# Expert outputs summed, normalised, joined with the residual and scattered tile by tile, in place of a final pass over all tokens

### Which function is being tuned?

```python
x = x + _layernorm(_L0_attn_ref(_layernorm(x), Wq, Wk, Wv, Wo, Wg1, Wg2, bg2, g_norm_weight))
x = x + _layernorm(_L0_ffn_ref(_layernorm(x), router_w, router_b, gate_w, up_w, down_w))

def _L0_ffn_ref(x, router_w, router_b, gate_w, up_w, down_w):
    logits = jnp.einsum('bth,he->bte', x, router_w) + router_b
    topv, topi = jax.lax.top_k(logits, 2)
    gates = jax.nn.softmax(topv, axis=-1)
    def body(acc, inputs):            # once for each of the 8 experts
        e, gw, uw, dw = inputs
        w = jnp.sum(gates * (topi == e), axis=-1)
        h = silu(x @ gw.T) * (x @ uw.T)
        return acc + (h @ dw.T) * w[..., None], None
    ...
```

### What does the change do?

The final pass, `after_attention` and its loads are gone. Every row of `expert_rows` carries, besides gate and destination, the address of the same token's row at the other expert, and the attention output x1 (row width 130 becomes 259 floats). `expert_out` is laid out like `expert_rows`, is filled with zeros during attention, and gets each tile's `y` by a plain DMA. GpSimd gathers the partner rows of a tile; only the token's later expert finds them, the other gets an address beyond the bounds. VectorE adds them, takes mean and variance, finds the reciprocal root by three Newton steps from an integer first guess, normalises and adds x1; GpSimd scatters the result to `out`. This work of tile t-2 and t-1 is laid between the products of tile t. ScalarE's eviction of tile n stands behind the first two silus of tile n+1. Addresses of tiles come from a table.

```diff
-XW = HID + 2
+GATE, PART, GOAL, X1 = HID, HID + 1, HID + 2, HID + 3
+XW = X1 + HID
...
+            def x1_to_rows(i, rows, tiles, landed):
+
+                part = slice(tiles[0], tiles[-1] + 1)
+                sp.wait_ge(x1_ready, FIRST + i * NT + tiles[-1] + 1)
+                settle(sp)
+                for k in range(2):
+                    sp.dma_start(rows[:, k, part, X1:XW], x1[:, part, :]).then_inc(landed, 16)
...
+            def clear(i):
+                sp.dma_start(seq(ysv, i), zero_rows).then_inc(ys_zero, 16)
...
+            def save(t):
+
+                first = first_of(t, E * CAP - ROWS)
+                sp.wait_ge(y_ready, FIRST + t * 2 + 2)
+                settle(sp)
+                sp.dma_start(ys_dram[bass.ds(first, ROWS)].rearrange("(t p) h -> p t h", p=P), y[:])\
+                  .then_inc(y_saved, 16)
+
+            def load_late(t):
+
+                first = first_of(t, E * CAP - ROWS)
+                sp.wait_ge(done_ready, FIRST + t)
+                settle(sp)
+                sp.dma_start(late[:], rows_at(first, slice(GOAL, XW))).then_inc(late_in, 16)
+
+            sp.wait_ge(ys_zero, 16 * S)
+            sp.wait_ge(scattered, 16 * 2 * NT * S)
+            load_rows(0)
+            load_tail(0)
+            load_rows(1)
+            load_rows(2)
+            load_tail(1)
+            save(0)
+            with sp.Fori(0, rest + 1) as n:
+                load_late(n)
+                load_rows(n + 3)
+                load_tail(n + 2)
+                save(n + 1)
+            load_late(rest + 1)
+            load_late(rest + 2)
+            sp.wait_ge(meta_in, rest * 16 + 48)
...
+            def evict(t):
+
+                act.wait_ge(y_psum, t + 2)
+                act.wait_ge(tail_kept, t + 2)
+                act.wait_ge(y_saved, t * 16 + 1)
+                act.wait_ge(total_ready, t * 2 + 1)
                 for k in range(2):
                     a(y[:, k, :], pO[k][:, 0, :], ACT.Copy, scale=tail[:, k, 0:1]).then_inc(y_ready, 1)
 
+            early, late_half = range(FB // 2), range(FB // 2, FB)
+            silus(0, early)
+            silus(0, late_half)
+            next_rows(0)
+            with act.Fori(0, rest + 2) as n:
+                silus(n + 1, early)
+                evict(n)
+                silus(n + 1, late_half)
+                next_rows(n + 1)
+            evict(rest + 2)
...
+            def keep_tail(t):
+
+                if not at_start(t):
+                    for k in range(2):
+                        dve.wait_ge(partner_in[k], t * 16)
+                dve.wait_ge(y_ready, FIRST + t * 2)
+                dve.wait_ge(meta_in, t * 16 + 16)
                 v.tensor_copy(tail[:].bitcast(U32), tail_next[:].bitcast(U32)).then_inc(tail_kept, 1)
+
+            def add_partner(t):
+
+                dve.wait_ge(y_ready, FIRST + t * 2 + 2)
+                for k in range(2):
+                    dve.wait_ge(partner_in[k], t * 16 + 16)
+                    if not at_start(t):
+                        dve.wait_ge(f_norm, t * 2 - 1 + k)
+                    v.tensor_tensor(total_y[:, k, :], y[:, k, :], partner[:, k, :], ALU.add)\
+                        .then_inc(total_ready, 1)
+
+            def row_stats(t):
+                dve.wait_ge(total_ready, FIRST + t * 2 + 2)
+                settle(dve)
+                for k in range(2):
+                    v.bn_stats(fst[:, k, :], total_y[:, k, :]).then_inc(f_stat, 1)
+
+            def row_aggr(t):
+                dve.wait_ge(f_stat, t * 2 + 2)
+                settle(dve)
+                for k in range(2):
+                    v.bn_aggr(fmv[:, k, :], fst[:, k, :]).then_inc(f_aggr, 1)
+
+            def half_var(t):
+                dve.wait_ge(f_aggr, t * 2 + 2)
+                v.tensor_scalar(fve[:], fmv[:, :, 1], LN_EPS, None, ALU.add).then_inc(f_var, 1)
+                v.tensor_scalar(fvh[:], fmv[:, :, 1], LN_EPS, -0.5, ALU.add, ALU.mult).then_inc(f_var, 1)
+
+            def halve_bits(t):
+                dve.wait_ge(f_var, t * 2 + 1)
+                v.tensor_scalar(fbits[:], fve[:].bitcast(I32), 1, None, ALU.arith_shift_right).then_inc(f_bits, 1)
+
+            def first_guess(t):
+                dve.wait_ge(f_bits, t + 1)
+                v.tensor_scalar(frs[:, 0, :].bitcast(I32), fbits[:], -1.0, float(0x5F3759DF), ALU.mult, ALU.add)\
+                    .then_inc(f_guess, 1)
+
+            def residue(t, r):
+
+                dve.wait_ge(f_guess, t * (NEWTON + 1) + r + 1)
+                if r == 0:
+                    dve.wait_ge(f_var, t * 2 + 2)
+                for k in range(2):
+                    v.scalar_tensor_tensor(out=fres[:, r % 2, k:k + 1], in0=fvh[:, k:k + 1],
+                                           scalar=frs[:, r, k:k + 1], in1=frs[:, r, k:k + 1],
+                                           op0=ALU.mult, op1=ALU.mult).then_inc(f_res, 1)
+
+            def better_guess(t, r):
+                dve.wait_ge(f_res, (t * NEWTON + r) * 2 + 2)
+                v.scalar_tensor_tensor(out=frs[:, r + 1, :], in0=fres[:, r % 2, :], scalar=1.5, in1=frs[:, r, :],
+                                       op0=ALU.add, op1=ALU.mult).then_inc(f_guess, 1)
+
+            def normalise(t):
+                dve.wait_ge(f_guess, (t + 1) * (NEWTON + 1))
+                for k in range(2):
+                    v.tensor_scalar(normed[:, k, :], total_y[:, k, :], fmv[:, k, 0:1], frs[:, NEWTON, k:k + 1],
+                                    ALU.subtract, ALU.mult).then_inc(f_norm, 1)
+
+            def keep_goal(t):
+                dve.wait_ge(late_in, t * 16 + 16)
+                if not at_start(t):
+                    dve.wait_ge(done_out, t * 32)
+                v.tensor_copy(goal_i[:], late[:, :, 0:1].bitcast(U32)).then_inc(goal_kept, 1)
+
+            def add_x1(t):
+                dve.wait_ge(f_norm, t * 2 + 2)
+                v.tensor_tensor(done[:], normed[:], late[:, :, 1:1 + HID], ALU.add).then_inc(done_ready, 1)
+
+            def tile(t, m, n):
+
+                if n is not None:
+                    half_var(n)
+                    halve_bits(n)
+                    first_guess(n)
+                    residue(n, 0)
+                    better_guess(n, 0)
+                    residue(n, 1)
+                    better_guess(n, 1)
+                multiply(t, 0)
+                if n is not None:
+                    residue(n, 2)
+                    better_guess(n, 2)
+                    normalise(n)
+                    keep_goal(n)
+                    add_x1(n)
+                multiply(t, 1)
+                multiply(t, 2)
+                multiply(t, 3)
+                keep_tail(t)
+                if m is not None:
+                    add_partner(m)
+                    row_stats(m)
+                    row_aggr(m)
+
+            def finish(t):
+                half_var(t)
+                halve_bits(t)
+                first_guess(t)
+                for r in range(NEWTON):
+                    residue(t, r)
+                    better_guess(t, r)
+                normalise(t)
+                keep_goal(t)
+                add_x1(t)
+
+            tile(0, None, None)
+            tile(1, 0, None)
+            tile(2, 1, 0)
+            with dve.Fori(0, rest) as n:
...
+            def gather(t, k):
+
+                if k == 0:
+                    pool.wait_ge(tail_kept, FIRST + t + 1)
                     settle(pool)
+                    pool.wait_ge(y_saved, FIRST + t * 16)
                     settle(pool)
+                pool.wait_ge(total_ready, t * 2 + k if not at_start(t) else FIRST)
+                settle(pool)
+                g.indirect_dma_start(
+                    out=partner[:, k, :], in_=ys_dram, out_offset=None,
+                    in_offset=bass.IndirectOffsetOnAxis(ap=tail[:, k, 1:2].bitcast(U32), axis=0),
+                    bounds_check=E * CAP - 1, oob_is_err=False).then_inc(partner_in[k], 16)
+
+            def hand_out(t, k):
+
+                if k == 0:
+                    pool.wait_ge(done_ready, FIRST + t + 1)
+                    settle(pool)
+                    pool.wait_ge(goal_kept, t + 1)
+                    settle(pool)
+                g.indirect_dma_start(
+                    out=ov, in_=done[:, k, :], in_offset=None,
+                    out_offset=bass.IndirectOffsetOnAxis(ap=goal_i[:, k, :], axis=0),
+                    bounds_check=T - 1, oob_is_err=False).then_inc(done_out, 16)
+
+            def move(t, n):
+                if n is not None:
+                    for k in range(2):
+                        hand_out(n, k)
+                if t is not None:
+                    for k in range(2):
+                        gather(t, k)
+
+            move(0, None)
```

More of the change, by code:

```diff
@@ L52 @@
 C_PAD = C_GOAL + 8
[L53 to L57, removed]
+PAD_ROWS = 10
+TILES_MOST = 72
+NEWTON = 3
+C_TNUM = C_PAD + 2 * PAD_ROWS
+C_BG = C_TNUM + TILES_MOST + 1
 C_GN = C_BG + PAIRS
@@ L189, in build @@
```

(126 more changed lines are left out.)

243 lines of the change are left out of this document (70 added, 173 removed).

### What does the profiler show before the change?

The page is one execution under the profiler, slowest core; times in us unless marked ns, Lnnn a source line. Parts: engine busy times, 40 slices in busy tenths (PEclk is TensorE's granted clock), DMA queues, the critical chain, the costliest instruction groups (busy, mean ns, idle before and its releaser), DMA issues.

```text
span 1363.2 us, 27696 instructions
## 1 busy us (share of the span) xinstructions
PE 1254.7 (92%) x8062; PEld 1048.1 (77%) x8062; DVE 791.5 (58%) x2380; ACT 675.0 (50%) x1717; POOL 550.7 (40%) x671
## 2 busy tenths in 40 slices
PE   8999999989989999998999999948999999999975
PEld 5877868768778687786877968737889998998952
DVE  6666776767667676677666766752333333333317
ACT  4655646547465373654744646323344444443426
POOL 2244453443634445345354453242333333333326
PEclk9999999999999898999999999968999999999998
DMA  6001010010100101001011010033311111111154
GB/s 253 9 25 32 8 39 10 29 31 8 39 16 23 31 10 37 16 23 31 14 33 31 8 31 12 24 132 90 113 47 49 50 49 47 47 47 46 47 209 188
DMA packets 59674, 67.47 MB, mean 49 GB/s; under 512 B 6896, under 2 KB 49664, under 8 KB 59264
## 3 DMA queue, kind: packets, MB, share of 16 engines
q1 hardware_dynamic: 49872, 45.29, 10.3%
q0 software_dynamic: 8448, 17.45, 3.8%
q10 hardware_dynamic: 1328, 4.41, 1.1%
HBM read 37.98 MB, written 29.15 MB: 49 GB/s over the span
## 4 chain that ended last, share of the span: by engine, by line
PE 72%; DVE 10%; issue 7%; DMA 5%; ACT 3%; another core or an unknown queue 1%; POOL 1%; DVEq 1%; POOLq 0%; SPq 0%; ACTq 0%
PE pA L580 8%; PE pO L757 8%; PE pO L596 8%; PE pO L598 6%; PE pW L625 4%; PE pA L562 4%; PE pO L570 4%; PE pA L748 3%; PE pA L749 3%; PE pJ L748 3%; PE pJ L749 3%; PE pJ L562 3%; PE pT L608 3%; DVE kT L1089 2%; DMA expert_out<-y,tail 2%
## 5 line engine op out<-in xcount | busy, mean ns | idle before, releaser
L1577 POOL DMA_INDIRECT expert_out<-y,tail x136 | 130.6, 960 | 266.3 <-ACT y L1023 239.1
L596 PE MATMUL pO<-vJ,aT 128*128 128x128 f32 x1024 | 194.0, 279 | 0.0
L874 ACT ACTIVATE sq<-pO 128x512 f32<-128x512 f32 x128 | 75.8, 592 | 214.4 <-PE pO L596 171.3
L598 PE MATMUL pO<-S_mid,qT 128*128 128x128 f32 x896 | 173.2, 275 | 0.0
L596 PEld LDWEIGHTS pO<-vJ,aT 128*128 128x128 f32 x1024 | 153.8, 192 | 14.7 <-issue 13.2
L570 PEld LDWEIGHTS pO<-vJ,kJ 128*128 128x128 f32 x448 | 69.5, 202 | 102.1 <-issue 56.5
L1137 DVE TENSOR_REDUCE ss<-sq 128x8 f32<-128x512 f32 x128 | 86.5, 676 | 101.1 <-ACT sq L874 101.1
L1509 POOL DMA_INDIRECT expert_rows<-x1n,rowi x120 | 117.5, 979 | 63.8 <-issue 42.7
L598 PEld LDWEIGHTS pO<-S_mid,qT 128*128 128x128 f32 x896 | 136.0, 192 | 0.0
L757 PE MATMUL pO<-wdown_sb,vJ 128*128 128x128 f32 x1088 | 134.3, 277 | 0.0
L580 PE MATMUL pA<-qT,kT 128*128 128x256 f32 x512 | 132.9, 383 | 0.0
(11 more groups left out here) (239 smaller groups left out, 2601.1 us busy)
## 6 DMA issues: line engine op xcount, KB each, us to landing
xt<-expert_rows SPq DMA_DIRECT2D x69, 130.0 KB
xa<-x SPq DMA_DIRECT2D x16, 256.0 KB, 2.8
xr<-x SPq DMA_DIRECT2D x16, 256.0 KB, 2.9
after_attention<-x SPq DMA_DIRECT2D x16, 256.0 KB, 2.4
arena<-after_attention ACTq DMA_DIRECT2D x8, 512.0 KB
expert_rows<-zeros SPq DMA_DIRECT2D x8, 390.0 KB
expert_out<-y,tail POOLq DMA_INDIRECT x136
wgate_sb<-wgate SPq DMA_DIRECT2D x1, 2048.0 KB, 9.4
```

The costliest lines, as they stand in the source:

```text
L596: last = mm(o, aT[:, c % 2, p, h * P:(h + 1) * P], vJ[:, c, p, :], start=True, stop=(c == 0))
L598: last = mm(o, qT[:, p, c, 2 * h:2 * h + 2, :].rearrange("p r c -> p (r c)"), S_mid[:, c, p, :], start=False, stop=True)
L1577: g.indirect_dma_start(out=ys_dram, in_=y[:, k, :], in_offset=None, out_offset=bass.IndirectOffsetOnAxis(ap=tail[:, k, 1:2].bitcast(U32), ...
```

### What were the times without the change?

| what | value |
|---|---|
| median of three runs | 1360.55 us (1358.76 to 1364.12) |
| the profiled execution's own time | 1365.02 us |
| its span in the trace | 1363.2 us |
| PE busy | 1254.7 us, 92% |
| DVE busy | 791.5 us, 58% |
| ACT busy | 675.0 us, 50% |
| POOL busy | 550.7 us, 40% |
| DMA | 67.47 MB, mean 49 GB/s |
| PE share of the chain that ended last | 72% |

### What was expected?

The prediction took VectorE to set the tile period after the change, at 7.6 us where TensorE had set 5.46. It summed 1360.5 + 146 for 68 tiles - 37 at the end + 8 around attention to 1477 us, range 1430 to 1525.

### Did it help?

Change in run time: +9.9%.

| | before | after |
|---|---|---|
| median | 1360.72 us (10 runs, 1354.68 to 1364.12) | 1493.48 us (10 runs, 1489.67 to 1505.32) |
| span in the trace | 1363.2 us | 1489.8 us |
| first silu to last silu of the bank `pA`, 68 tiles | 928.3 to 1307.2 us: 378.9 us, 5.66 us a tile | 933.8 to 1468.4 us: 534.6 us, 7.98 us a tile |
| end of the last down product to the end | 52.3 us | 17.7 us |

The time after is 1.0989 times that before, 95% interval 1.096 to 1.1017: slower.

A forecast was written before the change was run, and what follows sets the result against it.

The forecast's parts named there:

- TensorE sets the pace before: Expert tile loop before the change: TensorE takes 5.46 us from one down product to the next, 371 us for 68 tiles.
- 68 tiles would become longer: Expert tile loop: each tile goes from 5.46 to 7.6 us, adding 146 us over 68 tiles.
- VectorE's work then sets the period: Expert tile loop after the change: VectorE's operations total about 7.6 us a tile and set its period.
- products and tail copy: VectorE's work in each tile: four products of 0.425 us and the tail copy, put at 2.0 us.
- the Newton chain: VectorE in each tile: some thirteen tiny operations, nearly each waiting for the one before, put at 3.0 us.
- normalising, goal and residual: VectorE in each tile: two normalisations, the goal and the 256-column residual add, put at 1.3 us.
- adds and statistics: VectorE in each tile: two adds, two statistics and two aggregates, put at 1.6 us together.
- two copies 0.30 us apart: VectorE before the change: two dependent small copies start 0.30 us apart though each lasts 0.17 us.
- GpSimd's four indirect transfers fit beside this: Expert tile loop: GpSimd's four indirect transfers a tile run beside VectorE's work, with no time added for them.
- The final pass: End of the kernel: 52 us behind the last down product go, a 15 us drain stays, so 37 us are gained.
- Attention and the step to the experts: Around attention's end: wider scatters, padding, zeroing and the address table, allowed +8 us.
- The way to the other side: Tile loop: tiny operations cost little over 0.1 us, all hides in TensorE's 5.46 us: 1332 us; chance of faster 0.05.

### Why the prediction's time was right and its account of it was not

The main cause: each tile's four indirect transfers of GpSimd (two gathers of partner rows, two scatters of results) slow the engines beside them. With all four left out and every other engine's work kept, the kernel took 1386.04 us in place of 1493.48; with the two gathers alone 1434.32 us. With four transfers issued but nobody waiting for their data it still took 1463.11 us, so most of this is interference and not waiting for rows.

Between ScalarE's first and last silu, that is over the tile loop, the time grew by 155.7 us, from 378.9 to 534.6 us. Without the four transfers it is 433.2 us. So the transfers stand for 101.4 us, and 54.3 us come with the rest of the new work. There VectorE holds the chain of waits, and a tile takes 6.47 us in the mean where it took 5.66. Of the 101.4 us, 83.6 remain when nobody waits for the transfers' data.

Point by point:

- That TensorE sets the pace before, 5.46 us a tile, and that 68 tiles would become longer: right. The mean over the loop was 5.66 us, so the one tile read was a little fast. The time between the first and the last silu grew by 155.7 us; the forecast had 146 us.
- That VectorE's work then sets the period, at 7.6 us: wrong, in size and as the limit. Without the transfers the same VectorE program runs a tile in 6.46 us and holds the chain of waits. The terms were too large: products and tail copy 1.4 us, not 2.0; the Newton chain 2.35, not 3.0; normalising, goal and residual 1.0, not 1.3; only adds and statistics were a little small, 1.7 for 1.6. Whole durations had been added up for products that overlap (0.42 us long, 0.34 us apart), and the small operations had been priced by two copies 0.30 us apart, where those of the Newton chain that wait for each other start 0.20 us apart. In the changed kernel VectorE is 72% busy from 1100 to 1200 us, and the chain of waits, followed back from the last instruction, stays in SyncE's queue from 1100 to 1400 us. With one Newton step in place of three, six VectorE operations fewer in a tile, the kernel took 1465.07 us: about 28 us gained, 15.4 of them in the tile loop, where a VectorE limit gives 80.
- That GpSimd's four indirect transfers fit beside this: this is the step that failed. They do fit on GpSimd, 51% busy. But in the changed kernel two neighbouring instructions of SyncE, which issues the loads and stores of each tile, started about 0.7 us apart 218 times from 1000 to 1440 us, for 219 transfers, and never once the transfers were left out. The transfers add 7.98 - 6.47 = 1.51 us a tile, 101 us in all; the forecast had put them at nothing.
- That leaves two errors of opposite sign, about 1.1 us a tile too much for VectorE and 1.5 us too little for the transfers, which is why 1477 us came near to 1493.48. The near hit is luck: it doesn't bear out the account.
- The final pass: 52 us removed and 15 us of drain, so 37 us gained. Measured 52.3 and 17.7, so 34.6 us. Right.
- Attention and the step to the experts, 8 us allowed: the first silu came 5.5 us later, at 933.8 us. That fits but shows little: with edits made only behind attention it came between 922.2 and 936.1 us. So neither this cost nor that of zeroing 34 MB during attention can be told from the spread.
- The way to the other side, that all hides in TensorE's 5.46 us, fell short even without the transfers: 1386.04 us is still 1.9% slower than before.

SyncE's own instructions aren't the cause by themselves. With one table read for each tile in place of four the kernel took 1485.29 us, within the uncertainty of the changed one; the chain then ran mostly through TensorE, at a granted clock of 0.90, and the median silu started 1.4 to 2.4 us after its product was over. Nor is it the bounds check of the transfers: without it 1495.13 us. Plain DMA bandwidth is unlikely too: from 1100 to 1300 us the changed kernel moved 12.96 MB, and the one without the transfers 12.31 MB.

By the Trainium skill, "Perfetto Trace Analysis", section "DMA Instruction — SWDGE (GPSIMD)", the recorded end of a DMA instruction of GpSimd is when its descriptors are written, not when the data has moved. The traces agree: the last scatter is recorded from 1484.42 us for 0.98 us, and the span ends at 1489.8 us, 4.4 us later. A 1.0 us bar on GpSimd thus doesn't show how long its transfer goes on.

What stays open is by which path GpSimd's transfers delay SyncE's instructions and ScalarE's start; no run separates the writing of descriptors from the movement of the data. Open too is TensorE's clock. The granted clock was 0.91 to 0.92 from 1000 to 1300 us in the changed kernel, 0.98 to 1.00 with the two gathers alone, and 1.00 with no transfer. So a part of what the second pair of transfers costs can be slower products; no run tests that.

### What carries over to other kernels?

When work moves into a tile loop, look at the engine queues and not only at the busy shares: here no computing engine was over 80% busy in any 100 us from 1000 to 1400 us, and a loop that had run at TensorE's 5.46 us took 8 us. In a loop whose other queues are well filled, count each indirect transfer of a tile as a cost of the loop, here 0.35 to 0.41 us each, until a run without them says otherwise; leaving them out while keeping the waits is a cheap test. It isn't a fixed price: the kernel before had two scatters a tile beside a nearly idle SyncE, and TensorE was 99% busy. And a forecast that hits the time isn't yet a forecast that knows the cause: two lighter kernels, one for each suspected limit, showed at once that neither was the limit by itself.

### What did the runs show of the hardware?

- With GpSimd's indirect transfers, SyncE's read of a table entry took up to 0.72 us, against 0.27 us in the median and 0.355 us at most without them. The gaps between starts of SyncE's instructions, 0.66 to 0.74 us, come about once for each transfer with the bounds check (218 for 219) and without it (226 for 219), and more often with the gathers alone (143 for 112).
- In the median ScalarE's silus started 0.04 us after the recorded end of their product in the kernel before, whose two indirect scatters a tile ran beside a nearly idle SyncE, and with the gathers alone. In the changed kernel, with four transfers, they started 0.4 to 1.0 us late in the mean, by bank, and 1.4 to 2.0 us with one table read in place of four; with one Newton step, or with nobody waiting for the transfers' data, 0.2 to 0.4 us.
- The granted clock of the expert stage was 0.91 with PE at 77% busy (1100 to 1200 us of the changed kernel), and 1.00 without the transfers at 88%. The chain of the changed kernel didn't run through PE there; in the one with one table read it did, at 0.90. What the clock cost in time is not separated.
- A VectorE product of 0.42 us cost 0.34 us where the next operation didn't wait for it, and two tiny operations of which the second waits for the first started 0.20 us apart (the kernel without indirect transfers).
